# Mixture of experts: nine places for expert weights, eight buffers for fetched rows, and three small reorderings

## The diff under test

The ring of weights gets nine places: seven of their own, one over the activations `XT` and `XN` and one over `HS` and `XN`, loaded once these are dead. Fetched rows go through eight buffers instead of sixteen. The lists and slots move to other PSUM banks, and a wait goes with that. On ScalarE the copy of the third turned block goes ahead of the last root and of the table load. On GpSimd two of the four shared products come later. The slot transpose and its conversion come before the loop instead of in its second pass.

```diff
-        RING = 6
+        OWN, RING = 7, 9
...
-        XR = [sb(f"XR{q}", [P, ROW]) for q in range(PAIRED)]
+        HOLD = PAIRED // 2
+        XR = [sb(f"XR{q}", [P, ROW]) for q in range(HOLD)]
...
+        EGU += [in_place(g.XT[:, :, :]), in_place(HS[:, :, :])]
+        ED += [g.XN[:, EPT * u:EPT * u + EPT, :] for u in range(RING - OWN)]
...
-        d_e = [sem(f"d_e{n}") for n in range(RING)]
+        SETS = ((0,), (1,), (2, 3), (4, 5, 6), (7,), (8,))
+        d_e = [sem(f"d_e{k}") for k in range(len(SETS))]
+        set_of = lambda n: next(k for k, members in enumerate(SETS) if n % RING in members)
+        landed = lambda n: 48 * len(SETS[set_of(n)]) * (n // RING + 1)
...
-        KEYB, LISTB, SLOTB = 6, 0, 1
+        KEYB, LISTB, SLOTB = 6, 4, 7
...
-                for n in range(RING):
+                for n in range(OWN):
                     weights(n)
...
+                sp.wait_ge(gu_sh, len(shared_steps))
+                sp.wait_ge(d_rows, 16 * (B + 2))
+                weights(OWN)
+                sp.wait_ge(sh_ps, B)
+                weights(OWN + 1)
...
                 shared(0)
-                shared(1)
...
                 pool.tensor_scalar(WR_[:, :, :], wsel[:, :, :], ROUTE_SCALE * UPW, None, ALU.mult).then_inc(wp, 1)
+                shared(1)
...
                 shared(2)
-                shared(3)
...
+                    if q >= HOLD:
+                        pool.wait_ge(h_ok, q - HOLD + 1)
+                    if q == 2:
+                        shared(3)
-                    pool.indirect_dma_start(XR[q][:, :], None, rows_dram[:, :],
+                    pool.indirect_dma_start(XR[q % HOLD][:, :], None, rows_dram[:, :],
...
-                pe.wait_ge(sl_ok, 6)
                 pe.wait_ge(top_ok, 2 * LISTS - 1)
...
                 shared_down(5)
+                pe.wait_ge(idx_ok, 1)
...
                 gate_up(0)
+                pe.wait_ge(d_eb, 48)
+                pe.wait_ge(sh_ok, 3)
+                pe.transpose(g.ps[:, Y, 0:TILES_S], slot_raw[:, :],
+                             g.ident[0:TILES_S, 0:TILES_S]).then_inc(slot_ps, 1)
                 for q in range(PAIRED):
...
                     if q == 1:
-                        pe.wait_ge(d_eb, 48)
-                        pe.wait_ge(sh_ok, 3)
-                        pe.transpose(g.ps[:, Y, 0:TILES_S], slot_raw[:, :],
-                                     g.ident[0:TILES_S, 0:TILES_S]).then_inc(slot_ps, 1)
                         pe.wait_ge(tok_ok, 1)
...
                 for q in range(B):
+                    if q == B - 1:
+                        turned_norm(q - 1)
                     norm_root(act, g, n3, q)
-                    if q == B - 1:
-                        act.activation(primed[:, :], g.gate[0:1, 0:1], ACT.Sigmoid)
-                    if q >= 1:
+                    if 1 <= q < B - 1:
                         turned_norm(q - 1)
+                act.activation(primed[:, :], g.gate[0:1, 0:1], ACT.Sigmoid)
                 turned_norm(B - 1)
...
                 hidden(0)
+                dve.wait_ge(slot_ps, 2)
+                dve.tensor_scalar(slot_tok[:, :], g.ps[:, Y, 0:TILES_S], -1.0, float(T), ALU.mult,
+                                  ALU.add).then_inc(tok_ok, 1)
+                dve.wait_ge(tok_ok, 1)
```

More of the change, by code:

```diff
@@ L1282, in stage_moe @@
         eb = sb("eb", [P, E])
-        EGU = [sb(f"EGU{n}", [P, EPT, KT, 2, EI]) for n in range(RING)]
-        ED = [sb(f"ED{n}", [P, EPT, D]) for n in range(RING)]
+        EGU = [sb(f"EGU{n}", [P, EPT, KT, 2, EI]) for n in range(OWN)]
+        ED = [sb(f"ED{n}", [P, EPT, D]) for n in range(OWN)]
         SG = sb("SG", [P, NT, E])
@@ L1324, in stage_moe @@
         HS = sb("HS", [P, KT, T])
+        flat = lambda x: x.rearrange("p a b -> p (a b)")
+        in_place = lambda x: flat(x)[:, 0:EPT * KT * 2 * EI].rearrange("p (e k w n) -> p e k w n", e=EPT, k=KT, w=2)
+        EGU += [in_place(g.XT[:, :, :]), in_place(HS[:, :, :])]
+        ED += [g.XN[:, EPT * u:EPT * u + EPT, :] for u in range(RING - OWN)]
         SE = [sb(f"SE{u}", [P, EI]) for u in range(2)]
@@ L1380, in weights @@
                         sp.dma_start(EGU[r][:, 0:c, :, w, :], i[name][es].rearrange("e (k p) n -> p e k n", p=P)
-                                     ).then_inc(d_e[r], 16)
+                                     ).then_inc(d_e[set_of(n)], 16)
                     sp.dma_start(ED[r][:, 0:c], i["L1_ffn_W_down"][es].rearrange("e p n -> p e n")
-                                 ).then_inc(d_e[r], 16)
-                for n in range(RING):
+                                 ).then_inc(d_e[set_of(n)], 16)
+                for n in range(OWN):
                     weights(n)
@@ L1559, in turn_rows @@
                         pe.wait_ge(xg_ok, q - 1)
-                    if q == 1:
-                        pe.wait_ge(idx_ok, 1)
                     for k in range(KT):
-                        mm = pe.transpose(g.ps[:, XTB + q % 2, k * P:(k + 1) * P], XR[q][:, k * P:(k + 1) * P],
+                        mm = pe.transpose(g.ps[:, XTB + q % 2, k * P:(k + 1) * P], XR[q % HOLD][:, k * P:(k + 1) * P],
                                           g.ident[:, :])
@@ L1572, in gate_up @@
                     for e in (2 * q, 2 * q + 1):
-                        pe.wait_ge(d_e[e // EPT % RING], 48 * (e // EPT // RING + 1))
+                        pe.wait_ge(d_e[set_of(e // EPT)], landed(e // EPT))
                     for k in range(KT):
@@ L1826, in hidden @@
                         ins = dve.scalar_tensor_tensor(out=HR[q % 2][rows, :], in0=SE[q % 2][rows, :],
-                                                       scalar=XR[q][rows, D + 2 * q + h:D + 2 * q + h + 1],
+                                                       scalar=XR[q % HOLD][rows, D + 2 * q + h:D + 2 * q + h + 1],
                                                        in1=g.ps[rows, GU + q % 2, EI:2 * EI], op0=ALU.mult,
@@ L1841, in _ @@
                         hidden(q + 1)
[L1842 to L1846, removed]
                     if q >= 1:
```

## The program it belongs to

```python
# x: 1024 x 256 (after layernorm)
topk_idx, topk_w = _router(x, router_w, e_bias)      # sigmoid, best 3 of 8 groups, best 4 experts
# slots_token, slots_w: 32 experts x C = 40 slots, filled in token order
Xp = x[slots_token].reshape(E, C, d)
G = jnp.einsum('ecd,edi->eci', Xp, W_gate)
U = jnp.einsum('ecd,edi->eci', Xp, W_up)
Y = jnp.einsum('eci,eid->ecd', jax.nn.silu(G) * U, W_down)
Yf = Y.reshape(EC, d) * slots_w[:, None]
out = jnp.zeros((T, d), x.dtype).at[slots_token].add(Yf)
shared = jax.nn.silu(x @ shared_gate.T) * (x @ shared_up.T) @ shared_down.T
return (out + shared).reshape(b, s, d)
```

## The kernel as it stood

| what | value |
|---|---|
| median of 3 runs | 486.87 us (486.82 to 487.09) |
| profiled execution's own time | 488.47 us |
| span of the profiled execution | 486.7 us |
| granted TensorE clock, mean | 0.963 |
| TensorE busy | 441.7 us (91%) |
| VectorE / ScalarE / GpSimd busy | 304.5 / 251.7 / 187.6 us |
| last down product of the loop starts | 459.23 us |
| scatter products start | 463.88 us |

### Profiler output for the unedited kernel

The page is one execution under the profiler, slowest core; times in us unless marked ns, Lnnn a source line. Parts: engine busy times, 40 slices in busy tenths (PEclk is TensorE's granted clock), DMA queues, the critical chain, the costliest instruction groups (busy, mean ns, idle before and its releaser), DMA issues. The chain is left out here.

```text
span 486.7 us, 8853 instructions
## 1 busy us (share of the span) xinstructions
PE 441.7 (91%) x2723; PEld 280.9 (58%) x2723; DVE 304.5 (63%) x886; ACT 251.7 (52%) x628; POOL 187.6 (39%) x190
## 2 busy tenths in 40 slices
PE   5886989899978999999999999999998799896787
PEld 2675878676544555555555555555676746443376
DVE  3989799944255867676677767677436385363402
ACT  3682453645225767767666767766662231353300
POOL 3450403132506555565655545656440027440000
PEclk9995999999979999999999999999999889998889
DMA  7733000001004333424334332222006961499302
GB/s 253 197 96 89 3 0 1 1 2 44 23 22 109 68 96 74 109 76 110 87 73 110 75 98 56 48 60 65 24 2 169 310 194 30 91 267 251 109 25 88
DMA packets 61448, 43.81 MB, mean 90 GB/s; under 512 B 22955, under 2 KB 54502, under 8 KB 61414
## 3 DMA queue, kind: packets, MB, share of 16 engines
q1 hardware_dynamic: 60646, 41.04, 31.6%
q0 software_dynamic: 768, 2.36, 2.4%
HBM read 27.25 MB, written 2.23 MB: 61 GB/s over the span
## 5 line engine op out<-in xcount | busy, mean ns | idle before, releaser
L1172 POOL TENSOR_TENSOR PB<-PB,inv 128x512 f32<-128x512 f32 x64 | 66.5, 1039 | 77.2 <-DVE inv L1222 76.9
L1111 ACT ACTIVATE PB<-ps,low 128x256 f32<-128x256 f32 x128 | 59.5, 470 | 30.0 <-DVE low L1216 30.0
L275 POOL TENSOR_TENSOR rot<-rot 128x512 f32<-128x512 f32 x48 | 61.0, 1271 | 34.2 <-DMA rot<-rot 34.2
L1216 DVE TENSOR_REDUCE low<-ps 128x2 f32<-128x512 f32 x64 | 44.1, 689 | 38.9 <-PE ps L1028 37.8
L255 DVE TENSOR_TENSOR rot<-ps,sinq 128x512 f32<-128x512 f32 x48 | 33.2, 691 | 15.2 <-PE ps L242 13.1
L1036 PE MATMUL ps<-ident,PB 128*128 128x128 f32 x256 | 41.1, 283 | 1.7 <-POOL PB L1172 0.8
L1036 PEld LDWEIGHTS ps<-ident,PB 128*128 128x128 f32 x256 | 27.7, 141 | 24.6 <-issue 20.7
L1119 ACT ACTIVATE PTS<-ps 128x512 f32<-128x512 f32 x64 | 38.2, 597 | 7.2 <-PE ps L1036 5.1
L242 PE MATMUL ps<-XH,CH 128*128 128x512 f16 x96 | 37.2, 387 | 0.0
L242 PE MATMUL ps<-XL,CH 128*128 128x512 f16 x96 | 37.0, 385 | 0.0
L242 PE MATMUL ps<-XH,CL 128*128 128x512 f16 x96 | 36.9, 384 | 0.0
(11 more groups left out here) (240 smaller groups left out, 875.0 us busy)
## 6 DMA issues: line engine op xcount, KB each, us to landing
rot<-rot SPq DMA_DIRECT2D x64, 128.0 KB, 2.3
rot<-rot SPq DMA_DIRECT2D x64, 64.0 KB, 2.0
EGU<-in_L_ffn_W_gate_dram SPq DMA_DIRECT2D x10, 384.0 KB, 5.8
EGU<-in_L_ffn_W_up_dram SPq DMA_DIRECT2D x10, 384.0 KB, 6.0
ED<-in_L_ffn_W_down_dram SPq DMA_DIRECT2D x10, 384.0 KB, 6.7
rot<-in_L_ffn_W_dram SPq DMA_DIRECT2D x2, 1024.0 KB, 8.3
WQ<-in_L_xattn_Wq_dram SPq DMA_DIRECT2D x8, 256.0 KB, 2.9
WO<-in_L_xattn_Wo_dram SPq DMA_DIRECT2D x8, 256.0 KB, 3.1
```

The source lines that it names most:

```text
L275: pool.tensor_tensor(g.RO[:, n, x, :], g.RO[:, n, x, :], g.TC[x][:, :], ALU.add).then_inc(g.sum_ok, 1)
L1111: e = act.activation(PB[t % 2][:, h, :], g.ps[:, SC + t % 2, h * S:(h + 1) * S], ACT.Exp, bias=low[:, t % 2, h:h + 1], scale=-1.0, accum_o ...
L1172: pool.tensor_tensor(PB[t % 2][:, :, :], PB[t % 2][:, :, :], inv[:, t % 2, :].unsqueeze(2).broadcast_to([P, 2, S]), ALU.mult).then_inc(nor ...
L1216: dve.tensor_reduce(low[:, t % 2, :], g.ps[:, SC + t % 2, :].rearrange("p (h s) -> p h s", h=2), AX.X, ALU.min).then_inc(low_ok, 1)
```

## Expected

SyncE's queue, not TensorE, was taken to bound the expert loop: 486.87 us less 7.9 for the queue's shorter work and 3.6 for its earlier start gives 475.4 us, range 472.3 to 479.5.

## Measured

Faster: a run takes 2.5% less time than it did.

| what | before | after |
|---|---|---|
| median, us | 486.98 (4 runs) | 474.91 (4 runs, 474.65 to 475.87) |
| ratio | 1 | 0.9752, 95% interval 0.9709 to 0.9795 |
| profiled execution / its span, us | 488.47 / 486.7 | 475.87 / 474.0 |
| first pack starts, us | 423.39 | 422.02 |
| scatter products start, us | 463.88 | 452.84 |

Up to the last output product of the stage before, the profiled run after the change stands 0.9 us later than the one before (382.06 against 381.15 us). That is not counted as an effect of the change: the transposes behind that product start anywhere from 380.62 to 382.35 us in the runs here, and two kernels whose code is the same up to there, the one before among them, differ by 0.5 us.

What follows compares the result with a forecast made beforehand.

Steps and rivals of the forecast that it cites:

- The queue as binder: Expert loop: SyncE's queue, not TensorE, binds; its work up to the 33rd pack falls from 38.6 to 30.7 us, 7.9 less.
- the five slowed ones of before: SyncE's queue in the expert loop: five packs slowed behind weights, counted at 6.2 us within the 30.7.
- the waits for weights came from the same lateness: Expert loop: TensorE waits for weights because a refill stands behind packs in SyncE's late queue; no separate size.
- The earlier start: Ahead of the expert loop: the queue starts earlier through four smaller terms, together 3.6 us.
- the table load moved behind the third turned block: Before the loop: table load no longer precedes the third turned block's copy, on which TensorE waited; 2.0 us gained.
- the slot transpose: Done early, it removes the 1.9 us wait ahead of the first L1601.
- the token list's own PSUM bank: Ahead of the loop: the list in its own bank gives about 0.6 us.
- the shared product behind two row fetches: On GpSimd: the last shared product, now behind two row fetches, takes back about 0.9 us.
- The clock: A spared dip of TensorE's clock could add one or two us of gain; left out of the sum.
- The feared way to slower: SyncE's queue: all 33 packs issued at 1.25 us, 6.6 us more than before, giving 489.9 us; slower had chance 0.05.

## Review

### Why the prediction came out, and where its steps were off

**The main cause.** The change takes three of the five weight refills out of the stretch of SyncE's queue in which the packs (the small copies of expert results) are issued, where they held up the packs that the scatter (the products that put packed rows onto the tokens) waits for. From the first pack to the scatter's start the time fell from 40.5 to 30.8 us. With nine places alone, without the reorderings, the kernel took 478.82 us against 487.97, 9.1 us less. With three useless loads put back into the queue of the changed kernel, which TensorE never waited for, it took 484.84 us against 487.26 for the kernel before, and TensorE idled 7.7 us for packed rows: of 2.5% gained, 0.7% was left. The issues of these three loads took 7.3 us, and the scatter started 8.0 us later than in the changed kernel.

TensorE's own waits for weights are not the cause: with the reorderings and seven places they were all gone, and the time was still 483.00 us, against 483.79 with six places and 5.2 us of such waits. The trace of the kernel before agrees. From the second of the sixteen pairs of experts on, each pair's first pack went out 1.4 to 12.8 us after the pair's result was ready, so the queue never stood for want of a result. For pair 12 (counted from 0), the last that the scatter's first products need, the result was ready at the end of the first row here (VectorE's copy), and the second row is its first pack:

```profile
457.39 0.42 DVE L1835 TENSOR_TENSOR YS<-ps,YS 128x256 f16<-128x256 f32 x1 [0.19 <-ACT YS L1696]
460.49 0.71 SPq L1406 DMA_DIRECT2D wide<-YS  x1
```

The pack waited 2.7 us behind others. The profile's chain that ended last misleads here:

```profile
444.31 6.94 DMA ED<-in_L_ffn_W_down_dram
...
460.78 0.42 DVE YS L1835
461.20 0.04 issue
461.24 0.72 SPq L1406
```

It runs back from pair 12's second pack, at 461.24 us, through a wait for weights, because the copy of the last pair's result happened to end at 461.20.

**The queue as binder: right before the change, by a little no longer after it.** The prediction said that SyncE's queue and not TensorE sets the end of the expert loop, and that it would take 30.7 us instead of 38.6 up to the 33rd pack. The 38.6 ended with the 32nd pack; up to the end of the 33rd it was 39.2 (423.39 to 462.56 us). After the change it took 29.5 (422.02 to 451.53 us): the five packs behind the second refill had been priced as the five slowed ones of before, 1.25 us each, and took 3.69 together, 0.74 each; smaller terms went the other way. The gain was 9.7 us, not 7.9. And the queue no longer set the end: pair 2's first pack still went out 3.6 us after its result, but the queue caught up by pair 11, and the first packs of pairs 11 and 12 left within 0.03 us of their results. The pace is then TensorE's, 2.22 us a pair. A further refill taken out would bring little by this reading; that was not tried. That the waits for weights came from the same lateness fits what was measured: with six places and the refills issued by ScalarE, there was none.

**The earlier start: too large.** The prediction let the loop start 3.6 us sooner: 2.0 us for the table load moved behind the third turned block, 1.9 for the slot transpose, 0.6 for the token list's own PSUM bank, less 0.9 for the shared product behind two row fetches. The first pack came 1.4 us sooner, 2.3 with the lag taken out (0.9 us by which the stage before ended later in that run). The order on ScalarE gave its size (TensorE's wait of 1.87 us before the logits is gone, where the prediction took the 1.98 us of ScalarE's work, and the last logits start 2.2 us sooner, lag taken out). The slot transpose gave its size too (6.3 us from the first gate product to the first down product, now 4.3). The rest was mis-sized: the list gave 0.3 and not 0.6, since it then waited for VectorE; the shared product cost 1.3; the 16 products after the logits took 9.22 us in the chain instead of 8.69 (0.50 of the clock was granted from 388 to 392 us in both); and the first fetched rows, now in flight beside a late group of weights, held TensorE for about another 0.4 (with the same reorderings and six places, where no group is loaded at that time, the first pack came 2.7 us sooner, lag taken out). With the shared product put back alone the time stayed within the interval (476.06 us), as the fetched rows then cost 2 us more in waits.

**The clock: named, left out of the sum.** The prediction said that a spared dip of TensorE's clock could add one or two us. It added 1.7: before the change TensorE idled 3.6 us ahead of the scatter, 0.59 of the clock was granted from 464 to 468 us, and the scatter took 16.69 us; after a wait of 0.9 us the clock stayed at 1.00 and it took 15.02. Four us at 0.59 lose 1.6 us of full clock, which is about the difference. The first row is from before, the second from after (stretch and its length; busy us of TensorE, its weight loads, VectorE, ScalarE, GpSimd; granted clock; DMA share, GB/s):

```profile
464.00:468.00 4.00, 4.00 (x24) 2.95 (x23) 0.00 (x0) 0.00 (x0) 0.00 (x0) 0.59 0.17 54
456.00:460.00 4.00, 4.00 (x39) 3.58 (x37) 0.00 (x0) 0.00 (x0) 0.00 (x0) 1.00 0.06 22
```

The Trainium skill, "TensorE: Matmul & The Clock Gate", section "What's actually happening", says that the throttled state is the default and that activity releases it. The trace agrees: with the three useless loads TensorE idled 7.7 us up to 460.83 us, 0.50 was granted from 456 to 464 us, 1.2 of 2.4 GHz, and 1.00 again from 468 us on, and the scatter took 16.94 us.

So the direction held, and the mechanism up to the last two pairs before the scatter; the sum of 475.4 us lies 0.5 from the measured 474.91. Part of that closeness is luck: 1.3 to 2.2 us too much for the start, against 1.8 too little for the queue's gain and 1.7 of clock not counted.

**The feared way to slower,** all 33 packs issued at 1.25 us, did not come about (its own sum, 45 against 38.6 us, is 6.4 more and not 6.6). After the change no pack took over 1.3 us to issue, and the median was 0.71; with the useless loads put back, the two groups of five packs took 3.70 and 3.61 us, no more than the 3.69 above.

### What to carry to other kernels

When small, urgent copies and large refills share one issuing queue, price the queue like an engine: add up its issue times to the copy that the next stage waits for, and look for a long row of issues without a wait in it. More buffers helped here only as far as they took issues out of that stretch; a seventh place, which ended every wait for weights, brought almost nothing. A chain that ends in such a queue can name the wrong cause; compare when each result was ready with when its copy was issued. Moving the refills to another engine freed the queue here, but ScalarE, which works in the loop, then stood in their issue for up to 2.4 us at a time while the DMA engines were full.

### What the runs showed of the hardware that was not expected

- The time of an issue is not fixed. Behind the five refills of the kernel before, the first pack, 40 KB each time, took 0.74, 2.08, 2.32, 1.31 and 0.75 us. A pack could also be held with no refill ahead of it in its own queue, when ScalarE issued the refills. And behind the three useless loads the first pack took 0.74 to 0.77 us, while one part of these loads took 2.09 to issue. What decides which issue is held was not found. The longest of the kernel before, and the one beside ScalarE's refills:

```profile
439.33 2.32 SPq L1406 DMA_DIRECT2D wide<-YS  x1
430.93 1.69 SPq L1406 DMA_DIRECT2D wide<-YS  x1
```

- A row fetch beside a group of weights took long: the second fetch landed 6.48 us after its issue in the changed kernel, while the DMA engines were 0.64 to 0.86 busy (408 to 416 us). With the same reorderings and six places, where no group was loaded at that time, it landed after 3.3 us.

```profile
409.25 6.48 DMA XR<-token_rows,idx
```

- Idle time ahead of a dense stretch is paid twice, though not in proportion. The wait for packed rows and the scatter's time in the chain were 0.9 and 15.02 us with the whole change, 3.6 and 16.69 before it, 7.7 and 16.94 with the useless loads, 6.9 and 17.81 with seven places. With seven places the scatter started at 457.78 us, and 0.56 of the clock was still granted from 460 to 464 us; with the useless loads it started at 460.83, and 0.90 was granted from 464 to 468.
